# Graph network kernel: edges grouped as 512 consecutive ones, and the fourth edge stage's destination rows gathered during the second node stage

**Trace summary.** The page is one execution under the profiler, slowest core; times in us unless marked ns, Lnnn a source line. Parts: engine busy times, 40 slices in busy tenths (PEclk is TensorE's granted clock), DMA queues, the critical chain, the costliest instruction groups (busy, mean ns, idle before and its releaser), DMA issues. The chain is left out here.

```text
span 4671.7 us, 76979 instructions
## 1 busy us (share of the span) xinstructions
PE 3246.2 (69%) x17572; PEld 2647.1 (57%) x17572; DVE 2961.4 (63%) x13212; ACT 2223.5 (48%) x4761; POOL 2817.3 (60%) x2373
## 2 busy tenths in 40 slices
PE   1444443366666388878999999799976666666699
PEld 1433333355555255555666666599965555555698
DVE  3766666577677599976655555466666555555477
ACT  1322223243333388874444444466644333333598
POOL 5777777678888422227777777200007777777543
PEclk8666666665655699999999999899996666666799
DMA  8444444456666666645667666676642232232586
GB/s 302 100 90 91 89 92 93 87 123 147 145 145 145 191 213 211 212 141 129 147 149 154 144 152 147 158 218 216 217 139 47 46 45 45 46 45 46 164 273 236
DMA packets 434390, 651.65 MB, mean 139 GB/s; under 512 B 68872, under 2 KB 223390, under 8 KB 432903
## 3 DMA queue, kind: packets, MB, share of 16 engines
q1 hardware_dynamic: 276086, 468.85, 30.6%
q0 software_dynamic: 156800, 154.58, 22.6%
q10 hardware_dynamic: 1296, 26.16, 1.4%
HBM read 364.71 MB, written 284.62 MB: 139 GB/s over the span
## 5 line engine op out<-in xcount | busy, mean ns | idle before, releaser
L657 POOL DMA_INDIRECT sums<-edges_total,edges_scatter_to x784 | 1240.2, 1582 | 310.3 <-issue 230.4
L642 POOL DMA_INDIRECT edges_rows<-x,edges_index x784 | 752.2, 959 | 780.8 <-DVE edges_index L671 546.4
L147 DVE BATCH_NORM_STATS2 edges_stats<-edges_rows 128x6 f32<-128x128 f32 x1176 | 267.1, 281 | 812.4 <-DMA edges_rows<-x,edges_index 572.6
L819 PE MATMUL edges_p_tail<-edges_msg,edges_equal 128*128 128x256 f32 (+1 forms) x1960 | 446.3, 402 | 286.5 <-DVE edges_equal L801 219.2
L819 PEld LDWEIGHTS edges_p_tail<-edges_msg,edges_equal 128*128 128x128 f32 x1960 | 391.3, 256 | 394.0 <-DVE edges_equal L801 281.4
L197 ACT ACTIVATE edges_rows<-edges_rows,edges_shift,edges_rstd 128x128 f32<-128x128 f32 x1176 | 468.0, 480 | 260.2 <-DVE edges_shift L183 201.9
L642 POOL DMA_INDIRECT edges_rows<-in_x,edges_index x392 | 375.1, 957 | 141.2 <-issue 113.4
L819 PE MATMUL edges_p_tot<-edges_msg,edges_equal 128*128 128x129 f32 (+1 forms) x1960 | 420.6, 406 | 9.9 <-DVE edges_equal L801 6.3
L819 PEld LDWEIGHTS edges_p_tot<-edges_msg,edges_equal 128*128 128x128 f32 x1960 | 407.2, 318 | 20.9 <-issue 17.0
L948 PE MATMUL edges_p_turned<-ident,edges_rows 128*128 128x128 f32 x196 | 54.2, 431 | 464.3 <-ACT edges_rows L197 464.3
L1736 POOL TENSOR_TENSOR nodes_base<-nodes_x,c 128x512 f32<-128x512 f32 x98 | 124.6, 1272 | 368.3 <-DVE nodes_x L1791 368.3
(11 more groups left out here) (269 smaller groups left out, 8346.7 us busy)
## 6 DMA issues: line engine op xcount, KB each, us to landing
sums<-zeros SPq DMA_DIRECT2D x192, 264.0 KB
nodes_t<-sums SPq DMA_DIRECT2D x196, 258.0 KB, 2.8
x<-nodes_done SPq DMA_DIRECT2D x196, 256.0 KB, 3.1
nodes_x<-x SPq DMA_DIRECT2D x196, 256.0 KB, 3.0
nodes_t<-sums SPq DMA_DIRECT2D x98, 512.0 KB, 3.5
sums<-zeros ACTq DMA_DIRECT2D x9, 2838.0 KB, 41.2
sums<-zeros SPq DMA_DIRECT2D x192, 133.0 KB
sums<-zeros SPq DMA_DIRECT2D x192, 132.0 KB
```

Of the source, the lines that this page charges most:

```text
L147: ins = dve.bn_stats(stats[:, k, :], x)
L642: pool.indirect_dma_start(rows[:, b, j, :], None, of[:, :], bass.IndirectOffsetOnAxis(ap=index[:, b, j:j + 1], axis=0)).then_inc(s.gathere ...
L657: pool.indirect_dma_start(table[:, :], bass.IndirectOffsetOnAxis(ap=s.to[:, b, j:j + 1], axis=0), s.total[:, b, j, :], None, compute_op=AL ...
L819: ins = pe.matmul(to(j), pairs(s.equal[:, b % 2, :], k)[:, j * P:(j + 1) * P], messages(k), start=(k == j), stop=(k == J - 1))
```

**Timings so far.**

- median of 3 runs: 4678.15 us (4677.85 to 4682.66)
- the profiled execution's own time: 4673.46 us
- its span: 4671.7 us
- busy share of PE, DVE, ACT, POOL: 69%, 63%, 48%, 60%
- DMA, mean over the span: 139 GB/s

**Reference program.**

```python
src = jax.random.randint(..., (25000,), 0, 50000, jnp.int32)
dst = jax.random.randint(..., (25000,), 0, 50000, jnp.int32)
_o = jnp.argsort(dst, stable=True)
src = src[_o]
dst = dst[_o]
...
# layer 2
m = silu(concatenate([h[src], h[dst], edge_attr]) @ eW1 + eb1)
m = silu(m @ eW2 + eb2)
agg = segment_sum(m, src)
out = silu(concatenate([h, agg]) @ nW1 + nb1) @ nW2 + nb2
...
# layer 3
h = x @ enc_w + enc_b
sig = h @ sig_w + sig_b
sig = sig / max(norm(sig), 1e-12)
msg = relu(h @ msg_w + msg_b)
scores = sum(sig[src] * sig[dst], axis=-1)
w = softmax of scores over the edges of one src
comm = segment_sum(w[:, None] * msg[dst], src)
combined = relu(concatenate([h, comm]) @ agg_w + agg_b)
return combined @ dec_w + dec_b
...
# driver
h = maximum(_layernorm(x), 0); x = x + layer0(h)
h = maximum(_layernorm(x), 0); x = x + layer1(h)
h = maximum(_layernorm(x), 0); x = x + layer2(h)
h = maximum(_layernorm(x), 0); x = x + layer3(h)
```

**Patch.**

1. A group now holds 512 consecutive edges: partition `p`, column `4 g + j` holds edge `512 g + 4 p + j`. The ids are loaded as 49 rows of 512 and turned on TensorE into the keys by partition. The edge features are no longer kept on the chip: edges1 loads those of each group.
2. For each group the highest destination row is worked out, and from it the number of node groups that must be stored (`need`).
3. In nodes2, SyncE counts stored groups (`landed`), and GpSimd, for each edge group, waits for that count and then gathers its 512 destination rows into a buffer for all groups, `ahead`.
4. edges3 gathers source rows alone; the destination rows come from `ahead`, and are normalized into a buffer of their own.

```diff
-FULL_P = E // ET
-REST = E - FULL_P * ET
-EVEN_P = FULL_P // 16 * 16
+WHOLE_GROUPS = E // GROUP
+REST = E - WHOLE_GROUPS * GROUP
+REST_P = REST // J
...
-        g.X = [a["x"], None, table("x2", NPAD, D), table("x3", NPAD, D)]
+        g.X = [a["x"], None, table("x2", NPAD, D), g.T[1]]
         g.ident = keep("ident", [P, P])
         g.before = keep("before", [P, GROUP])
         g.src = keep("src_key", [P, ET])
         g.dst = keep("dst_key", [P, ET])
         g.src_row = keep("src_row", [P, ET])
         g.spare = keep("spare", [P, J])
-        g.ew = keep("ew", [P, ET])
-        g.ef = keep("ef", [P, ET * 16])
-        g.zeros = keep("zeros", [P, zero_chunks(g.T[0], FIRST_CHUNKS)[1]])
+        g.ef = a["edge_attr_16"]
+        g.dst_index = keep("dst_index", [P, ET], I32)
+        g.need = keep("need", [1, EDGE_GROUPS], I32)
...
+        with ExitStack() as early:
+            g.zeros = early.enter_context(nc.sbuf_tensor("zeros", [P, zero_chunks(g.T[0], FIRST_CHUNKS)[1]], F32))
+            with ExitStack() as late:
+                q = prepare(nc, a, g, late)
+                edges0(nc, g, q)
+            edges1(nc, g)
+            nodes1(nc, g)
+            edges2(nc, g)
+        with ExitStack() as ahead:
+            g.ahead = ahead.enter_context(nc.sbuf_tensor("dst_rows_ahead", [P, ET, D], F32))
+            g.gathered_ahead = [ahead.enter_context(nc.semaphore(f"gathered_ahead{k}")) for k in range(2)]
+            nodes2(nc, g)
+            edges3(nc, g)
...
-def of_edges(to, of, width):
-
-
-    row = ET * width
-    parts = [(0, EVEN_P, row), (EVEN_P, FULL_P, row), (FULL_P, FULL_P + 1, REST * width)]
-    return [(to[lo:hi, 0:n], of[lo * row:lo * row + (hi - lo) * n].rearrange("(p t) -> p t", t=n))
-            for lo, hi, n in parts]
+def of_edges(to, of):
+
+
+    return [(to[0:WHOLE_GROUPS, :], of[0:WHOLE_GROUPS * GROUP].rearrange("(g e) -> g e", e=GROUP)),
+            (to[WHOLE_GROUPS:EDGE_GROUPS, 0:REST], of[WHOLE_GROUPS * GROUP:E].rearrange("(g e) -> g e", g=1))]
+
+
+def by_j(t):
+
+    return t.rearrange("g (p j) -> g j p", j=J)
...
-                    for j in range(J):
-                        ins = pool.memset(ids[:, :].rearrange("p (t j) -> p t j", j=J)[:, :, j],
-                                          SPARE + j * P + FULL_P)
-                    ins.then_inc(cleared, 1)
+                    pool.iota(ids[:, :].rearrange("g (p j) -> g p j", j=J), [[1, P], [P, J]], base=SPARE,
+                              channel_multiplier=0).then_inc(cleared, 1)
...
+                pe.wait_ge(grouped, 2)
+                for k in range(2):
+                    for j in range(J):
+                        at = (k * J + j) * EDGE_GROUPS
+                        ins = pe.transpose(p_keys[:, at:at + EDGE_GROUPS], q.by_group[:, k, j, :],
+                                           g.ident[0:EDGE_GROUPS, 0:EDGE_GROUPS])
+                    ins.then_inc(keys_turned, 1)
...
+                    dve.tensor_copy(q.by_group[:, k, :, :], by_j(raw[k][:, :])).then_inc(grouped, 1)
+                for k, key in enumerate((g.src, g.dst)):
+                    dve.wait_ge(keys_turned, 2)
+                    dve.tensor_copy(key[:, :].rearrange("p (g j) -> p j g", j=J),
+                                    p_keys[:, k * ET:(k + 1) * ET].rearrange("p (j g) -> p j g", j=J)
+                                    ).then_inc(keys_set, 1)
+                dve.wait_ge(keys_set, 2)
+                dve.tensor_scalar(g.dst_index[:, :], g.dst[:, :], float(N - 1), None, ALU.min)
...
-    for k, of in enumerate((g.src, g.ew)):
-        pe.transpose(pT[:, k * P:(k + 1) * P], of[:, 0:P], g.ident[:, :])
-        ins = pe.transpose(pT[0:ET - P, (2 + k) * P:(3 + k) * P], of[:, P:ET], g.ident[:, :])
-    ins.then_inc(q.tiles_turned, 1)
+    pe.wait_ge(q.reach_ready, 1)
+    pe.transpose(pT[0:1, 0:EDGE_GROUPS], q.reach[:, :], g.ident[0:EDGE_GROUPS, 0:EDGE_GROUPS]
+                 ).then_inc(q.reach_turned, 1)
...
-    dve.wait_ge(q.tiles_turned, 1)
-    dve.tensor_copy(g.by_tile[:, :, 0, :], pT[:, 0:2 * P].rearrange("p (k c) -> p k c", k=2))
-    dve.tensor_copy(g.by_tile[0:ET - P, :, 1, :], pT[0:ET - P, 2 * P:4 * P].rearrange(
-        "p (k c) -> p k c", k=2)).then_inc(q.tiles_copied, 1)
+    dve.wait_ge(q.graph, 16 * len(q.graph_loads))
+    dve.tensor_copy(q.by_group[:, 2, :, :], by_j(q.raw_ew[:, :])).then_inc(q.tiles_copied, 1)
+
+    link.done(dve.tensor_scalar(q.bounded[:, :], q.by_group[:, 1, :, :].rearrange("g j p -> g (j p)"), float(N - 1),
+                                None, ALU.min))
+    link.wait(dve, 0)
+    dve.tensor_reduce(q.reach[:, :], q.bounded[:, :], AXX, ALU.max).then_inc(q.reach_ready, 1)
+    dve.wait_ge(q.reach_turned, 1)
+    link.done(dve.tensor_copy(q.reach_row[:, :], pT[0:1, 0:EDGE_GROUPS]))
+    link.wait(dve, 0)
+    link.done(dve.tensor_scalar(q.reach_row[:, :], q.reach_row[:, :], 9, None, ALU.logical_shift_right))
+    link.wait(dve, 0)
+    dve.tensor_scalar(g.need[:, :], q.reach_row[:, :], 1.0, None, ALU.add)
 
 
 def store_tiles(sp, g, q):
 
     sp.wait_ge(q.tiles_copied, 1)
-    for k, to in enumerate((g.key_rows, g.ew_rows)):
-        sp.dma_start(to[0:P, :], g.by_tile[:, k, 0, :]).then_inc(g.tiles_stored, 16)
-        sp.dma_start(to[P:ET, :], g.by_tile[0:ET - P, k, 1, :]).then_inc(g.tiles_stored, 16)
+    for k, to in ((0, g.key_rows), (2, g.ew_rows)):
+        sp.dma_start(to.rearrange("(g j) p -> g (j p)", j=J), q.by_group[:, k, :, :].rearrange("g j p -> g (j p)")
+                     ).then_inc(g.tiles_stored, 16)
+    sp.wait_ge(g.tiles_stored, 32)
...
+                    grp = RING * i + b
+                    n = REST_P if isinstance(i, int) and grp == WHOLE_GROUPS else P
+                    sp.dma_start(x_rows[:, b, :, :], g.xs[bass.ds(grp * P, P), :].rearrange(
                         "p (j d) -> p j d", j=J)).then_inc(loaded[b], 16)
+                    sp.dma_start(feat[0:n, b, :], g.ef[bass.ds(grp * GROUP, n * J), :].rearrange(
+                        "(p j) d -> p (j d)", j=J)).then_inc(loaded[b], 16)
...
-                def stage_features(i, b):
-                    grp = RING * i + b
-                    if beyond(i, b, 1):
-                        dve.wait_ge(f_turned, grp)
-                    dve.tensor_scalar(feat[:, :], g.ef[:, bass.ds(grp * (J * 16), J * 16)], 0.0, None,
-                                      ALU.add).then_inc(feat_ready, 1)
...
-        s = edge_space(nc, ctx, "edges3", [(g.X[3], g.src), (g.X[3], g.dst)], D + 1)
+        s = edge_space(nc, ctx, "edges3", [(g.X[3], g.src)], D + 1)
         sb, sem = s.sb, s.sem
         S = 2 * J
+        h_dst = sb("h_dst", [P, RING, J, D])
+
+        def dst_rows(i, b):
+            return [g.ahead[:, bass.ds((RING * i + b) * J + j, 1), :].rearrange("p o d -> p (o d)") for j in range(J)]
+
+        def src_rows(b):
+            return [s.rows[0][:, b, j, :] for j in range(J)]
...
+                dve.wait_ge(g.gathered_ahead[0], 16 * J * WHOLE_GROUPS)
...
-                    moments(dve, RING * i + b, norm_chain, [s.rows[k][:, b, j, :] for k in range(2)
-                                                            for j in range(J)], w.stats, w.mv, w.spot, between)
+                    if isinstance(i, int) and RING * i + b == WHOLE_GROUPS:
+                        dve.wait_ge(g.gathered_ahead[1], 16 * J)
+                    moments(dve, RING * i + b, norm_chain, src_rows(b) + dst_rows(i, b), w.stats, w.mv, w.spot, between)
...
-                    for k in range(2):
+                    for k, rows in enumerate((s.rows[0], h_dst)):
                         for j in range(J):
-                            ins = pe.transpose(turned[:, k, j * P:(j + 1) * P], s.rows[k][:, b, j, :], g.ident[:, :])
+                            ins = pe.transpose(turned[:, k, j * P:(j + 1) * P], rows[:, b, j, :], g.ident[:, :])
...
-                    norm_relu(act, [s.rows[k][:, b, j, :] for k in range(2) for j in range(J)], w
-                              ).then_inc(normed, 1)
+                    if beyond(i, b, RING):
+                        act.wait_ge(h_turned, RING * (i - 1) + b + 1)
+                    norm_relu(act, src_rows(b), w)
+                    for j, x in enumerate(dst_rows(i, b)):
+                        ins = act.activation(h_dst[:, b, j, :], x, ACT.Relu, bias=w.shift[:, J + j:J + j + 1],
+                                             scale=w.rstd[:, J + j:J + j + 1])
+                    ins.then_inc(normed, 1)
...
+                def land(i, b):
+
+                    sp.wait_ge(stored[b], 16 * (i + 1))
+                    sp.sem_inc(landed, 1)
+
                 for b in range(NR):
                     load(0, b)
                     if b < RING:
                         load_t2(0, b)
-                pipeline(sp, NODE_GROUPS, [(3, reload_t2), (5, store), (5, reload)], NR, loops)
-                for b in range(NR):
-                    sp.wait_ge(stored[b], 16 * len(range(b, NODE_GROUPS, NR)))
```

(69 more changed lines are left out.)

**Outcome.** New time over old: 0.9532, so faster.

| | before | after |
|---|---|---|
| median of 4 runs | 4678.0 us (4676.57 to 4682.66) | 4460.07 us (4459.36 to 4461.34) |
| ratio | 1 | 0.9532, 95% interval 0.952 to 0.9544 |
| span of the profiled execution | 4671.7 us | 4459.6 us |

The medians differ by 217.9 us and the spans by 212.1: the profiled execution before took 4673.46 us, 4.5 under its median, and the one after 4461.34, 1.3 over it. The results of the node stages, which each appear 98 times, cut both traces at the same places. First the groups that write `nodes_done` in the trace before, then those of the trace after (the two numbers after the durations are the first and the last start in us).

A forecast was written before the change was run, and what follows sets the result against it. The prediction took GpSimd's issue of indirect transfers to bound edges3. From 4678 us it took off 235 for edges3 and added 8 for the entry, giving 4451 us, range 4425 to 4492.

The forecast's parts named there:

- That the gathers would be hidden in nodes2: In nodes2: the moved gathers' 247 us run on idle GpSimd; TensorE keeps pace, 0 to 10 us lost to contention.
- The gain in edges3: In edges3: four of eight gathers leave each group; at edges1's 13.0 us a group, 235 us come off.
- The entry into edges3: At the start of edges3: up to eight gathers, 10 us, follow nodes2's last store, less time already waited: about +8 us.
- What would bind next: In edges3 after the change: TensorE at 10.9 us a group, then VectorE at 9.8, both under GpSimd's 12.8.

**Why the prediction was right, and where a term was off.**

**The main cause.** In the stage edges3, GpSimd's issue of indirect transfers set the pace: eight gathers at 1.26 us and four accumulating scatters at 1.93 us, gap included, for each of 49 groups. The change takes 196 gathers out of that row and into nodes2, the stage before, in which GpSimd was idle. From the first gather of edges3 to the first result of nodes3 the time fell from 899.6 to 670.0 us, and with 15.5 us given back at the entry and 2.1 us before, this is all of the 212.1 us between the two spans. With the new grouping alone, and all gathers in edges3, the kernel took 4673.66 us beside 4676.09 for the kernel before, measured along with it (ratio 0.9993, 0.9983 to 1.0002).

The Trainium skill, "DMA: Bandwidth & Descriptors", section "SWDGE vs HWDGE vs iDMA", says that for transfers issued by GpSimd its cores compute the descriptors in software. No run here looks inside GpSimd, but its busy time fits: a gather keeps it for 956 ns on average when all rows lie anywhere in the table, for 956 ns when those of every second gather lie close together, and for 947 ns where all do, in nodes2.

**That the gathers would be hidden in nodes2** was right. TensorE was busy for 463 of 470 us there and kept that; the stage took 466.8 us from its first to its last result before, after, and with the gathers left out, while the DMA share went from 0.66 to 0.76. It depends on an early start, which the new grouping allows: when every gather waited for the last stored rows, the kernel took 4699.37 us, 239.3 more than with the change and 0.5% more than before.

**The gain in edges3** was forecast as 235 us, from the 13.0 us a group of edges1, a stage that has four gathers and four scatters a group already; it was 229.7 us. The issue time saved is 196 x 1.25 = 245 us; in the steady part a group went from 17.7 to 12.7 us. But at the start of the stage GpSimd used to gather five groups of rows for 50 us before its first scatter, and that covered the time until the first sums were there. With half the gathers it is done sooner and waits: 3.98 us for indices and 13.10 us for the first totals, 17 us together, so that 245 - 17 = 228 us remain. The forecast took the pace of edges1 as an average and did not say where such a loss would come from; it was 5 us too high.

**The entry into edges3** is the term that was mis-sized. The forecast said that up to eight gathers, 10 us, would follow the last store, less what the block already waited, +8 us in all. The eight gathers came as said, from 3480.16 to 3489.85 us, 9.7 us. What it left out is the end of the block: GpSimd's drain finished at 3496.7 us, 6.9 us after its last gather, with nothing on the DMA engines in the last 5.4 us, and the semaphores of all other engines at the barrier follow at 3496.9. VectorE's idle time at the entry went from 2.3 to 17.9 us, +15.6. With the gathers of nodes2 left out it was 2.2 us, and the kernel took 4443.61 us, 16.5 less than with the change. The forecast of +8 us was thus 7.6 too low. With 5.3 us too much for edges3 and 2.1 us before the first result of nodes2 (which came between 3008.4 and 3013.4 us in the runs that have the new grouping, so I make nothing of it), the two profiled executions lie 15 us closer together than forecast, 212.1 us apart and not 227. The medians, 4678.0 and 4460.07 us, are 217.9 apart, 9 short of the forecast; the other 6 us are the distance of the two profiled executions from their medians.

**What would bind next.** The forecast put TensorE at 10.9 us a group and VectorE at 9.8, from their busy times, both under GpSimd's 12.8, and GpSimd was indeed still the limit after the change. The margin was thinner than 1.9 us. With two of the four remaining gathers of each group left out as well, 98 issues or 122 us of issue time, the kernel took 4432.62 us, only 27.5 less, and a group took 12.0 us in the steady part where it took 12.7. Busy time per group is not the length of an engine's turn: TensorE's turn also holds its waits for ScalarE to copy what it has just turned or summed, and with them it comes to about 11.7 us in that run. That TensorE is what binds there is a reading of one trace, and no run tested it.

**What to carry to other kernels.**

Where the engine that issues transfers is the limit and its waits are all "issue", count issues: moving them to a stage in which that engine is idle gave back their number times their price (245 us), less what the shorter start of the stage no longer covered (17 us). It does so only until the next engine's whole turn is reached: leaving out 98 more issues gave 27.5 us and not 122. To hide a gather under the stage that makes its rows, the order of the work has to let most of it start early; here sorted edges in consecutive groups do that, and with every gather held until the last rows were stored the same move lost 0.5%. The last pieces still land on the barrier, and bring the issuing engine's drain with them.

**What the runs showed of the hardware.**

- GpSimd's drain at the end of a block costs microseconds after indirect transfers even when nothing is left on the DMA engines. After the gathers in nodes2 it ended 6.9 us after the last one, the last 5.4 us of them with a DMA share of 0.00, and 6.9 us again when all 196 followed the last store and not eight. The edge blocks wait for all their scatters before it. After the change their drains took 6.1 us (edges0, eight gathers a group) and 4.0 us (edges3, four), and 5.9 us in edges3 with two gathers a group; the lines are these three ends, the third from the kernel with two source gathers left out:

```profile
L900 POOLq DRAIN  x1: 6097/6097/6097, 920.6 to 920.6; - x1
```
```profile
L1485 POOLq DRAIN  x1: 3977/3977/3977, 4156.1 to 4156.1; - x1
```
```profile
L1486 POOLq DRAIN  x1: 5855/5855/5855, 4129.2 to 4129.2; - x1
```

  In the kernel before, with eight gathers a group, that of edges3 took 6.1 us. So its length does not simply follow the number of gathers. What the drain waits for was not tried. The Trainium skill, "VectorE: DVE Perf Modes", section "The DRAIN you can't avoid", tells of a second kind of DRAIN, boilerplate at a kernel's start and end, constant at about 12 ns on every engine. The drains at the end of nodes2 are not alike: 7 ns on SyncE, 905 on VectorE and 12811 on GpSimd.
- The price of an indirect gather on GpSimd did not depend on the spread of its rows: 956 ns mean in edges3 both with all rows from the whole table and with those of every second gather from one neighbourhood, and 947 ns in nodes2, with rows of one neighbourhood alone. What lengthened it a little was a scatter just before: 1.02 us for the gather right behind one, 0.94 to 0.98 behind another gather, in edges3 of both kernels. Hence 971 ns on average there after the change, with four gathers to four scatters.
- A second reader of DRAM beside a TensorE-bound stage was free at a DMA share of 0.76, with eight buffers for the node rows and four for the sums: 466.8 us with it and without.
